# Rotated feature slots copied inside SBUF, slot by slot, instead of loaded from copies in DRAM

### Which function is being tuned?

```python
e = stack([tbl_f[ids[:, f]] for f in range(39)], axis=1)          # 2048 x 39 x 16
def cin_layer(h, h0, W, b):
    z = einsum('bhd,bmd->bhmd', h, h0)                            # all pairs
    y = einsum('oc,bcd->bod', W, z.reshape(B, -1, 16)) + b[None, :, None]
    return relu(y)
y0 = cin_layer(e, e, W0, b0)                                      # 128 outputs
direct1 = cin_layer(y0[:, :64], e, W1, b1)                        # 128 outputs
z = sum(concatenate([y0[:, 64:], direct1], axis=1), axis=-1)      # 2048 x 192
h = concatenate([z, dense_ctx], axis=1)
h = relu(h @ W_top1 + b_top1); h = relu(h @ W_top2 + b_top2)
y = h @ W_top3
```

### What was edited?

The DRAM copies, their two stores per tile and their semaphores are gone. SyncE waits for the base of the tile and copies each rotated slot from slot 0 of the same buffer, SBUF to SBUF. A slot that begins at feature `turn` takes rows `turn` to 127 of the base in one DMA, and what is then missing at its end, `turn` rows, from row 11 on in a second. The pairs of row counts, in order of slots, are 125 + 3, 119 + 9, 113 + 15, 107 + 21, 101 + 27, 95 + 33, 108 + 20, 102 + 26, 96 + 32, 90 + 38, 123 + 5, 117 + 11, 97 + 31, 91 + 37, 124 + 4, 118 + 10, 112 + 16 and 106 + 22; the last slot is one DMA of 64 rows. That is 37 DMAs per tile in place of 7 and the 2 stores. The semaphore of each of the seven groups counts all DMAs of its slots. ScalarE overwrites a base only when all seven groups of tile t - 2 have landed, and the unused half of the last slot is zeroed once at the start.

```diff
+def pieces(slot):
+    turn, n = STRIDE * ROTATIONS[slot] % F, H1 if slot == HALF_SLOT else 128
+    return [(0, turn, min(n, 128 - turn))] + ([(128 - turn, 128 % F, n - 128 + turn)] if n > 128 - turn else [])
...
         def rots_in(t, j):
-            return run_sems[j][t % 2], 16 * nth(t)
+            return run_sems[j][t % 2], 16 * nth(t) * sum(len(pieces(s)) for s in range(*RUNS[j]))
...
             def rotations(t):
+                base = rots[t % 2][:, 1, :]
                 for j, (lo, hi) in enumerate(RUNS):
                     if t >= 3:
                         sp.wait_ge(z_made, number[(t - 2, 1, (hi - 1) // 2)] + 1)
-                    src = bass.AP(tensor=copies.tensor, offset=(t * COPIES * F + first_copy_row(lo)) * COLS,
-                                  ap=[[COLS, 128], [6 * COLS, hi - lo], [1, COLS]])
-                    sp.dma_start(rot(t, lo, hi), src).then_inc(rots_in(t, j)[0], 16)
+                    for s in range(lo, hi):
+                        for to, at, n in pieces(s):
+                            sp.dma_start(rots[t % 2][to:to + n, 1 + s, :], base[at:at + n, :])\
+                                .then_inc(rots_in(t, j)[0], 16)

             for t in range(1, NT):
-                sp.wait_ge(copied[t % 2], 2 * 16 * nth(t))
+                sp.wait_ge(base_made, t + 1)
                 rotations(t)
...
             def base_out(t):
...
                 if t >= 3:
-                    act.wait_ge(copied[t % 2], 2 * 16 * nth(t - 2))
+                    for j in range(len(RUNS)):
+                        act.wait_ge(*rots_in(t - 2, j))
                 nc.scalar.activation(rots[t % 2][:, 0:2, :], slot(("base", t)), ACT.Copy).then_inc(base_made, 1)
-
-            def copy_features(t):
-                base = rots[t % 2][:, 1, :]
-                act.wait_ge(base_made, t + 1)
-                act.dma_start(copies[t, 0:K0, :], base[0:K0, :]).then_inc(copied[t % 2], 16)
-                act.dma_start(copies[t, K0:COPIES * F, :], base[0:COPIES * F - K0, :]).then_inc(copied[t % 2], 16)
```

More of the change, by code:

```diff
@@ L18 @@
 C0, C1 = 7, 20
-COPIES = 5
 ROTATIONS = [0] + list(range(18, 0, -3)) + list(range(16, 0, -3)) + list(range(17, 0, -3)) + [C1 - 1]
@@ L59, in layer1_feature @@
     return rotated(p % H1 if slot == HALF_SLOT else p, ROTATIONS[slot])
-def first_copy_row(slot):
-    r, c = ROTATIONS[slot] % THIRDS, ROTATIONS[slot] // THIRDS
-    return F + STRIDE * r - 6 * c
+def pieces(slot):
+    turn, n = STRIDE * ROTATIONS[slot] % F, H1 if slot == HALF_SLOT else 128
+    return [(0, turn, min(n, 128 - turn))] + ([(128 - turn, 128 % F, n - 128 + turn)] if n > 128 - turn else [])
 def bent(p):
@@ L115, in dlrm_cin_program @@
 def dlrm_cin_program(nc, dense_t, ids, first_row, tables, w0_a, w0_b, b0, w1_all, b1, wt1, bt1, wt2, bt2, wt3,
-                     sel_bent, sel_slots, copies, out):
+                     sel_bent, sel_slots, out):
     f32, bf16, i32 = mybir.dt.float32, mybir.dt.bfloat16, mybir.dt.int32
@@ L203, in dlrm_cin_program @@
         base_made = sem("base_made")
-        copied = [sem(f"copied{k}") for k in range(2)]
         run_sems = [[sem(f"rots_in{lo}_{k}") for k in range(2)] for lo, _ in RUNS]
@@ L494, in _ @@
             base_out(1)
-            copy_features(1)
             layer0_out(1)
@@ L500, in _ @@
             base_out(2)
-            copy_features(2)
             prepare(3)
@@ L504, in _ @@
             base_out(3)
-            copy_features(3)
             layer1_out(1)
@@ L508, in _ @@
             base_out(4)
-            copy_features(4)
             layer0_out(3)
@@ L513, in _ @@
             base_out(5)
-            copy_features(5)
             for t in range(3, NT):
@@ L524, in _ @@
                     base_out(t + 3)
-                    copy_features(t + 3)
                 if t == MLP_T:
@@ L600, in _ @@
             nc.vector.memset(feats[:, 1, :], 0.0)
+            for k in range(2):
+                nc.vector.memset(rots[k][H1:128, C1, :], 0.0)
             nc.vector.memset(relus[0:H1, :, 1, :], 0.0).then_inc(zeroed, 1)
@@ L696 @@
           for n, a in per_core[0].items()}
-    copies = nc.dram_tensor("copies", (NT, COPIES * F, COLS), mybir.dt.float32, kind="Internal").ap()
     out = nc.dram_tensor("scores", (B, 1), mybir.dt.float32, kind="ExternalOutput").ap()
@@ L700 @@
                      ap["b0"], ap["w1_all"], ap["b1"], ap["wt1"], ap["bt1"], ap["wt2"], ap["bt2"], ap["wt3"],
-                     ap["sel_bent"], ap["sel_slots"], copies, out)
+                     ap["sel_bent"], ap["sel_slots"], out)
     r = run_bass_kernel_spmd(nc, per_core, core_ids=list(range(CORES)))
```

### Where does the old version spend its time?

One profiled execution on the slowest core, in us unless ns is written; L12 is line 12 of the kernel. 1 busy time (PEld: TensorE's weight loads), 2 busy tenths in 40 slices (PEclk: granted clock), 3 DMA queues, 4 the chain that ended last, 5 costly groups with the idle time before them and its releaser, 6 DMA issues.

```text
span 255.5 us, 1684 instructions; the slowest of 8 cores (247.4 to 255.5 us)
## 1 busy us (share of the span) xinstructions
PE 218.3 (85%) x556; PEld 98.3 (38%) x561; DVE 156.2 (61%) x151; ACT 44.8 (18%) x81; POOL 92.9 (36%) x84
## 2 busy tenths in 40 slices
PE   0007979999899987998976989999999999989956
PEld 0002434443344433443423334434443654334535
DVE  3105276579279906997968759858975774853010
ACT  2002041040213011212115011400301131010021
POOL 3877555446556873888878200000000000000000
PEclk9999999999999999999997999999999999999965
DMA  5913403798278959959987989957970000000000
GB/s 120 324 40 70 94 5 66 201 282 306 73 208 271 338 144 259 328 180 278 297 272 207 338 293 309 328 221 255 250 276 0 0 3 0 0 0 0 0 0 0
DMA packets 24471, 42.40 MB, mean 166 GB/s; under 512 B 3545, under 2 KB 5354, under 8 KB 24335
## 3 DMA queue, kind: packets, MB, share of 16 engines
q1 hardware_dynamic: 18676, 37.14, 45.8%
q10 hardware_dynamic: 3227, 4.50, 5.3%
q0 software_dynamic: 2560, 0.66, 3.7%
HBM read 39.49 MB, written 2.80 MB: 166 GB/s over the span
## 4 chain that ended last, share of the span: by engine, by line
PE 76%; issue 7%; DVE 6%; ACT 4%; POOL 4%; DMA 2%; ACTq 0%; DVEq 0%
PE ps L325 66%; POOL rows L285 4%; PE ps L312 4%; DVE z L560 3%; PE ps L363 2%; ACT relus L453 1%; DMA copies<-rots 1%; PE ps L356 1%; DMA rows<-tables,idx 1%; PE ps L305 1%; DVE ep L578 1%; PE ps L343 1%; DVE feats L584 1%; ACT y L444 1%; PE ps L369 1%
## 5 line engine op out<-in xcount | busy, mean ns | idle before, releaser
L325 PE MATMUL ps<-z,w1s 128*128 128x512 f32 (+1 forms) x320 | 145.8, 601 | 5.4 <-ACT relus L453 3.9
L285 POOL DMA_INDIRECT rows<-tables,idx x80 | 92.7, 1159 | 49.0 <-DVE z L560 27.0
L560 DVE TENSOR_TENSOR z<-rots,y 128x1024 f32<-128x1024 f32 x70 | 83.1, 1221 | 21.0 <-PE ps L325 20.8
L325 PEld LDWEIGHTS ps<-z,w1s 128*128 128x128 f32 (+1 forms) x320 | 59.9, 191 | 81.3 <-issue 68.2
L325 PE MATMUL ps<-z,w0s 117*128 117x512 f32 x112 | 51.9, 604 | 1.4 <-DVE z L560 1.4
L325 PEld LDWEIGHTS ps<-z,w0s 117*128 117x128 f32 x112 | 21.5, 194 | 26.7 <-issue 23.6
L560 DVE TENSOR_TENSOR z<-rots 117x1024 f32<-117x1024 f32 (+1 forms) x20 | 21.6, 1086 | 13.9 <-issue 8.6
L304 PE MATMUL ps<-ep,selb 128*128 128x512 bf16 x5 | 2.1, 420 | 21.0 <-DVE ep L578 21.0
L560 DVE TENSOR_TENSOR z<-ps,rots 117x1024 f32<-117x1024 f32 (+1 forms) x12 | 12.8, 1089 | 11.6 <-issue 4.4
L560 DVE TENSOR_TENSOR z<-ps,y 128x1024 f32<-128x1024 f32 x10 | 12.2, 1220 | 10.7 <-ACT y L444 6.3
L444 ACT ACTIVATE y<-ps,bias 64x512 f32<-64x512 f32 x16 | 10.9, 681 | 42.6 <-PE ps L325 33.7
(11 more groups left out here) (27 smaller groups left out, 47.4 us busy)
## 6 DMA issues: line engine op xcount, KB each, us to landing
rots<-copies SPq DMA_DIRECT2D x42, 768.0 KB, 11.6
rots<-copies SPq DMA_DIRECT2D x7, 256.0 KB, 15.7
copies<-rots ACTq DMA_DIRECT2D x7, 234.0 KB
w1s<-w_all SPq DMA_DIRECT2D x1, 1280.0 KB, 12.1
rows<-tables,idx POOLq DMA_INDIRECT x80, 5.9
copies<-rots ACTq DMA_DIRECT2D x7, 156.0 KB
sels<-sel_slots ACTq DMA_DIRECT2D x1, 640.0 KB, 9.4
top<-wt ACTq DMA_DIRECT2D x1, 512.0 KB, 4.5
```

The source lines that it names most:

```text
L285: pool.indirect_dma_start(rows[:, t, j * D:(j + 1) * D], None, tables, bass.IndirectOffsetOnAxis(ap=idx[:, at:at + 1], axis=0))\
L325: last = nc.tensor.matmul(accs[layer], weights, z[0:r, n % NZ, c, :], start=first_step and c == 0, stop=final and c == len(chunks(layer, i ...
L560: nc.vector.tensor_tensor(z[0:r, n % NZ, 0:w, :], operand, factor.unsqueeze(1).to_broadcast([r, w, COLS]), ALU.mult).then_inc(z_made, 1)
```

### What were the times without the change?

| | |
|---|---|
| median of 3 runs | 258.84 us (256.53 to 261.25) |
| the profiled execution | 257.33 us |
| its span, slowest of 8 cores | 255.5 us |
| TensorE busy | 218.3 us (85%) |
| VectorE busy | 156.2 us (61%) |
| ScalarE busy | 44.8 us (18%) |
| GpSimd busy | 92.9 us (36%) |
| DMA packets and bytes | 24471, 42.40 MB |
| chain that ended last | TensorE 76%, issue 7%, VectorE 6% |

### What did the forecast say?

The first engine's 5,880 rows in seven tiles were taken to bound the kernel: 40 us before rotations, 394 to 588 us of rows, 27 us at the end; 573 us at about 86 ns per row, range 465 to 660 us.

### What happened to the run time?

New time over old: 2.2155, so slower.

| | before | after |
|---|---|---|
| median of 6 runs each | 257.89 us (256.53 to 261.25) | 570.26 us (569.26 to 573.63) |
| ratio, 95% interval | | 2.2155 [2.2057, 2.2253] |
| span of the slowest core | 255.5 us | 571.8 us |
| TensorE busy | 218.3 us (85%) | 258.3 us (45%) |

A forecast was written before the change was run, and what follows sets the result against it.

The forecast's parts named there:

- The main cause: Loads of rotated slots: each transfer uses the largest engine count up to 16 dividing its rows; first engine carries 840 per tile.
- an even deal: Strongest opposing case for the slot loads: rows dealt evenly whatever their count, TensorE stays the limit, 254 us; within 2%: 0.10.
- The price of a row: Slot loads on the first engine: 67 to 100 ns per packet, about 86 ns for the middle forecast.
- The two ends: Before rotations can start, 40 us; from the start of the last product to the kernel's end, 27 us.
- TensorE hidden inside the loads: During the slot loads: TensorE's 218 us of work overlap them and add nothing to the sum.
- The saved trip to DRAM: Before each tile's slot loads: the change removes the 3.18 us for copies in DRAM.

### Why was the prediction right, and where it was not?

**The main cause.** The kernel went from 257.89 to 570.26 us because the row counts of the new DMAs deal badly over the 16 DMA engines. The times fit this deal: a DMA runs on the largest number of engines, up to 16, that divides its row count, and the engine with the most rows sets the pace. Counts such as 125 + 3, 113 + 15 or 97 + 31 then put 840 of a tile's 2368 rows of 2 KB on the fullest engine, where an even deal gives 148. While a DMA of 107 rows, which divides over one engine only, was under way, the DMA share was 0.07, about one engine of 16. With nothing changed but the cut of each slot, 64 + 64 rows in place of those counts, the kernel took 259.2 us: the same 37 DMAs per tile, inside SBUF. With the old copies in DRAM, but loaded in the new counts, it took 582.01 us. With 62 + 66 rows, 31 + 6 on the fullest engine, it took 463.65 us. The Trainium skill, DMA: Bandwidth & Descriptors, section "Why a DMA increments its semaphore by 16 and not by 1", states the rule of the largest divisor; the runs here agree with it, at 85.7 to 87.2 ns per row in three kernels. Whether the narrow DMAs all begin on the same engine, as the forecast counted, or simply pass one after the other stays open: both give the same sum of rows. The prediction wrote that 36 of a tile's 37 DMAs have uneven counts; four of these, of 96, 32, 112 and 16 rows, divide by 16, and its 840 rows count them so.

**The price of a row: within its bounds, its middle value partly luck.** The forecast took 67 to 100 ns, the times of a packet on the two queues of the kernel before, and about 86 ns between them, a value that no row of that kernel gives. Between the first issue and the last product, 509.5 us for 5,880 rows are 86.7 ns. That is a pace and not the time of a packet: packets took 95 ns on average in the changed kernel, and behind a DMA of 107 rows one passed every 82 ns.

**The two ends: mis-sized, and in opposite directions.** The forecast put 40 us ahead of the loads and 27 us behind the last product. It was 44.7 and 571.8 - 554.2 = 17.6 us. In the kernel before, where TensorE was the bottleneck, it had 68 matmuls left to run in these 27 us; in the changed kernel, where it waited for the slots, 44. With 64 + 64 rows, where TensorE sets the pace again, the end took 25.8 us and 68 matmuls. So that term could not be carried over. The errors, 4.7 us and 3.5 us more for the start and the rows and 9.4 us less for the end, cancel in the sum of 573 us, which is luck.

**TensorE hidden inside the loads: right, but its work did not stay 218 us.** It was busy 258.3 us: its clock fell to 0.50 of full speed, 1.2 GHz, in stretches in which it had stood still, and a matmul of layer 0 took 782 ns on average in place of 604. The slots set the pace all the same: SyncE, which issues their DMAs, waited only 0.8 us in all for products to free a slot, where it waited 30.1 us before.

**The saved trip to DRAM: wrong as a gain.** The prediction said that the change removes 3.18 us per tile, and that with an even deal the kernel would end at 254 us. With 64 + 64 rows, which do deal evenly, it took 259.2 us, 1.0075 [1.0044, 1.0106] of before. In the chain of the kernel before, the trip stands only once, 3.18 of 255.5 us, so there was little to win. And the step left out the issuing: with 64 + 64 rows SyncE needed 0.58 us for each of 37 DMAs and issued almost without a pause, 24.5 us per tile, where before it needed 7 issues of 0.49 us in the median. VectorE waited 15.2 us for rotated slots in place of 0.7 us, and 26.4 us in place of 13.0 us in waits that the profile puts down to nothing. That the issues take what the DRAM trip gave back is a reading of this trace and not shown; no run had fewer DMAs.

### What carries over to other kernels?

Before splitting a transfer, write down the row count of each piece and its largest divisor up to 16: a cut at 64 + 64 came within 1% of the kernel before, where 62 + 66 took 204 us more, and a window of rows can often be cut elsewhere when the source repeats. When DMA time grows while bytes and packet time stay, read the DMA share in a window of one transfer: 0.07 of 16 engines is about one engine at work. And count the issues against the tile's time, here 37 at 0.58 to 0.66 us in a tile of some 24 us.

### What did the hardware show that was not expected?

The stall of a narrow transfer does not show on its own issue but on the next one: in the changed kernel the DMAs of 113 and 107 rows were issued in 0.63 and 0.65 us, and SyncE then stood 8.48 and 6.42 us on the DMAs of 15 and 21 rows behind them. It goes by the divisor and not by the size: behind 118 rows (two engines by the count) the next issue took 5.35 us, behind 117 rows (13 engines) 0.75 us. So one narrow transfer also holds back the wide ones queued behind it, and the longest issues of a list name the victims, not the cause. For 2 KB rows the source made little difference to the pace of the uneven kernels: 86.7 ns per row out of SBUF and 87.2 ns out of DRAM.
